# Residual buffers, the first tile's chain and the last tiles' banks in the output stage of an attention and feed-forward layer

### What does this kernel compute?

```python
# _layernorm: (x - mean) / sqrt(var + 1e-5), no gain, no bias
def attn(x):                       # per batch, 16 heads of 128
    q, k, v = x @ Wq + bq, x @ Wk + bk, x @ Wv + bv
    probs = softmax(q @ k.T * 128 ** -0.5 + causal)
    return (probs @ v) @ Wo + bo
def ffn(x):                        # per token
    scale = max(max(abs(x)), 1e-7) / 127
    q = clip(round(x / scale), -128, 127)
    return float16((q @ weight.T) * scale * w_scale + bias)
x = x + _layernorm(attn(_layernorm(x)))
x = x + _layernorm(ffn(_layernorm(x)))
```

### What does the change do?

- x1 has four buffers. The load for tile j+2 is issued after the store of tile j-2 has landed; tile 3's load waits for no store.
- The transposed tile `qx` has one buffer (and two for the last two tiles, in the place of Wo's columns). The transpose of tile j waits for f(j-1).
- GpSimd adds the feed-forward bias in four parts of 512 columns, each after its own eviction, where it added 2048 columns at once. Its last residual of tile NQ-2 goes to VectorE.
- The first tile's norm, residual, second norm and scale stand on VectorE between the evictions of the second tile's Wo product (`o_out(4)` to `o_out(7)`), ahead of the last softmax inversion. ScalarE's norm of tile 0 stands ahead of its last copies of values.
- The row of Wo's bias is loaded in head H-2, where it was head H-1.
- The last tile's feed-forward product goes to banks 0 to 3 and no longer waits for the evictions of the tile before it; tile NQ-2's product is evicted into a place of its own, `fo1`.

```diff
@@ -344,13 +344,17 @@
         ysb = [at("ysb%d" % p, [128, 512], F32, A + 8 * KB * p + even) for p in range(2)]
         x1 = [at("x1_0", [128, C], F32, A), at("x1_1", [128, C], F32, A + 8 * KB),
-              at("x1_2", [128, C], F32, A + 24 * KB)]
+              at("x1_2", [128, C], F32, A + 24 * KB), at("x1_3", [128, C], F32, A + 56 * KB)]
         wrk = at("wrk", [128, C], F32, A + 16 * KB)
         yj = at("yj", [128, 2, H, 128], BF16, A + 32 * KB)
         bohl = at("bohl", [128, C], BF16, A + 40 * KB)
         qn = at("qn", [128, C], BF16, A + 44 * KB)
         fo = at("fo", [128, C], F32, A + 48 * KB)
-        qx = at("qx", [128, 2, KC, 128], BF16, A + 56 * KB)
+        qx0 = at("qx0", [128, KC, 128], BF16, A + 64 * KB)
+
+        late = base + 14 * KC * 512
+        qx1 = [at("qx1_%d" % i, [128, KC, 128], BF16, late + 4 * KB * i) for i in range(2)]
+        fo1 = at("fo1", [128, C], F32, late + 8 * KB)
         wsc = at("wsc", [128, C], F32, A + 68 * KB)
         fb = at("fb", [128, C], F32, A + 76 * KB)
         bof = at("bof", [128, C], F32, A + 68 * KB)
...
+
+        def qx(pl, j):
+
+            return qx1[j - pl.NQ + 2] if j >= pl.NQ - 2 else qx0
+
+        def ffn(pl, j):
+
+            return fo1 if j == pl.NQ - 2 else fo
         def tile_order(pl):
...
@@ -420,13 +432,25 @@
                              ).then_inc(S["yj%d" % (j % 2)], 16)
             def load_xc(j):
-                if j >= 3:
-                    w.wait_ge("out%d" % (j % 3), 16 * (j // 3))
+                if j >= 4:
+                    w.wait_ge("out%d" % (j % 4), 16 * (j // 4))
                 if j == 0:
                     w.wait_ge("y_ev", H * NC - 1)
                 t = pl.q0 + j
-                sp.dma_start(out=x1[j % 3][:, :], in_=x_seq[t * 128:(t + 1) * 128, :]
-                             ).then_inc(S["xc%d" % (j % 3)], 16)
+                sp.dma_start(out=x1[j % 4][:, :], in_=x_seq[t * 128:(t + 1) * 128, :]
+                             ).then_inc(S["xc%d" % (j % 4)], 16)
+
+            def transpose(j):
+
+                w.wait_ge("qn_ok", j + 1)
+                if j >= NQ - 2:
+                    w.wait_ge("o_mm", 4 * NQ)
+                elif j >= 1:
+                    w.wait_ge("f_mm", 4 * j)
+                else:
+                    w.wait_ge("y_ev", H * NC)
+                sp.dma_start_transpose(out=qx(pl, j)[:, :, :], in_=qn[:, :]
+                                       ).then_inc(S["qx%d" % (j % 2)], 16)
             def load_x(t):
                 if t >= 3:
...
@@ -471,7 +495,7 @@
             for h in range(H):
                 if h >= 1 and h + 1 < H:
                     load_v(sp, w, pl, h + 1)
-                if h == H - 1:
+                if h == H - 2:
                     w.wait_ge("job_mm", pl.kq_end[H - 2])
                     sp.dma_start(out=bof[0:1, :], in_=bo_row).then_inc(S["bo_in"], 16)
                     sp.dma_start(out=bof[32:33, :], in_=bo_row).then_inc(S["bo_in"], 16)
...
@@ -493,32 +517,32 @@
             for i in range(4):
                 w.wait_ge("ys%d" % i, 16 * len(range(i, H * NC, 4)))
             load_xc(2)
+            w.wait_ge("den_mm", H * pl.NB)
+            load_xc(3)
             w.wait_ge("ln2", 1)
             sp.dma_start(out=wsc[:, :], in_=wsc_b).then_inc(S["cw_in"], 16)
-            for j in range(1, NQ + 2):
-                if j <= NQ:
-                    w.wait_ge("qn_ok", j)
-                    if j >= 3:
-                        w.wait_ge("f_mm", 4 * (j - 2))
-                    sp.dma_start_transpose(out=qx[:, (j - 1) % 2, :, :], in_=qn[:, :]
-                                           ).then_inc(S["qx%d" % ((j - 1) % 2)], 16)
+            for j in range(1, NQ):
+                if j + 2 < NQ:
+                    load_y(j + 2)
+                transpose(j - 1)
                 if j == 1:
                     w.wait_ge("ln2", 2)
                     sp.dma_start(out=fb[:, :], in_=fbias_b).then_inc(S["cf_in"], 16)
-                if j >= 3:
-                    store_out(sp, w, j - 3)
-                    if j < NQ:
-                        load_xc(j)
-                if j + 2 < NQ:
-                    load_y(j + 2)
+                if j == NQ - 1:
+                    transpose(j)
+                if j >= 2:
+                    store_out(sp, w, j - 2)
+                if 2 <= j < NQ - 2:
+                    load_xc(j + 2)
+            store_out(sp, w, NQ - 2)
             for n in range(4):
                 w.wait_ge("tl_ok", n + 1)
                 sp.dma_start(out=out_t[(NQ - 1) * 128:NQ * 128, n * 512:(n + 1) * 512],
-                             in_=x1[(NQ - 1) % 3][:, n * 512:(n + 1) * 512]
+                             in_=x1[(NQ - 1) % 4][:, n * 512:(n + 1) * 512]
                              ).then_inc(S["out_l"], 16)
             w.wait_ge("out_l", 64)
-            for i in range(3):
-                w.wait_ge("out%d" % i, 16 * len(range(i, NQ - 1, 3)))
+            for i in range(4):
+                w.wait_ge("out%d" % i, 16 * len(range(i, NQ - 1, 4)))
         def load_v(sp, w, pl, h):
             g, p = h // 4, h % 2
...
@@ -636,12 +660,11 @@
             w.wait_ge("bo_ok", 1)
             w.wait_ge("cf_in", 16)
             for j in range(pl.NQ - 1):
-                w.wait_ge("f_ev", 4 * j + 4)
-                g.tensor_tensor(fo[:, :], fo[:, :], fb[:, :], ALU.add).then_inc(S["fb_ok"], 1)
-            j = pl.NQ - 2
-            w.wait_ge("ln4", j + 1)
-            g.tensor_tensor(x1[j % 3][:, :], fo[:, :], x1[j % 3][:, :], ALU.add
-                            ).then_inc(S["res_ok"], 1)
+                for n in range(4):
+                    part = ffn(pl, j)[:, n * 512:(n + 1) * 512]
+                    w.wait_ge("f_ev", 4 * j + n + 1)
+                    g.tensor_tensor(part, part, fb[:, n * 512:(n + 1) * 512], ALU.add
+                                    ).then_inc(S["fb_ok"], 1)
         def tensor_program(pe, pl):
...
@@ -850,12 +873,15 @@
                         w.wait_ge("lo_ok", H * NC)
                         w.wait_ge("misc_rd", len(pl.misc))
                         w.wait_ge("job_ev", pl.kq_end[H - 1] + 8)
+                    if j == NQ - 1:
+                        w.wait_ge("ln2", NQ)
                     for n in range(4):
                         w.wait_ge("w8%d" % n, 16)
-                        if j >= 1:
+                        if 1 <= j < NQ - 1:
                             w.wait_ge("f_ev", 4 * (j - 1) + n + 1)
                         for kc in range(KC):
-                            mm = pe.matmul(ps[:, 4 + n, :], qx[:, j % 2, kc, :], w8_cols(n, kc),
+                            mm = pe.matmul(ps[:, n if j == NQ - 1 else 4 + n, :],
+                                           qx(pl, j)[:, kc, :], w8_cols(n, kc),
                                            start=(kc == 0), stop=(kc == KC - 1))
                         mm.then_inc(S["f_mm"], 1)
...
@@ -935,10 +962,6 @@
                     i += 1
                 if j < NQ:
                     deviation(i)
-                    if j == 0:
-                        for s in range(H * N, H * N + LAG + 1):
-                            if pl.copy_due(s):
-                                copy_values(*pl.copy_due(s))
                     w.wait_ge("nm_c", i + 1)
                     if j >= 1:
                         w.wait_ge("qn_ok", j)
@@ -947,11 +970,15 @@
                         w.wait_ge("job_ev", pl.kq_end[H - 1] + 4 * j + 4)
                     a.activation(wrk[:, :], src, AF.Identity, bias=c_nm[:, i % 4:i % 4 + 1],
                                  scale=c_rs[:, i % 4:i % 4 + 1]).then_inc(S["ln2"], 1)
+                    if j == 0:
+                        for s in range(H * N, H * N + LAG + 1):
+                            if pl.copy_due(s):
+                                copy_values(*pl.copy_due(s))
                     i += 1
                     deviation(i)
                     w.wait_ge("nm_c", i + 1)
                     w.wait_ge("x1_ok", j + 1)
-                    a.activation(wrk[:, :], x1[j % 3][:, :], AF.Identity,
+                    a.activation(wrk[:, :], x1[j % 4][:, :], AF.Identity,
                                  bias=c_nm[:, i % 4:i % 4 + 1],
                                  scale=c_rs[:, i % 4:i % 4 + 1]).then_inc(S["ln3"], 1)
                     i += 1
...
@@ -1161,8 +1188,8 @@
             for i in range(4):
                 w.wait_ge("vs%d" % i, 16 * len(range(i, NG * NK, 4)))
-            for s in range(H * N + END + 1):
-                if 1 <= s <= H * N:
...
@@ -1180,9 +1207,6 @@
                 for jj in range(8):
                     if s - 1 - (H - 1) * N == pl.o_done[jj]:
                         o_out(jj)
-                if s == H * N + 1:
-                    w.wait_ge("bn_o", 4)
-                    norm_end(bn_o[0], 0, "c")
             def quant_scale(j):
@@ -1199,6 +1223,8 @@
                 w.wait_ge("qt_ok", j + 1)
                 if j >= 1:
```

(133 more changed lines are left out.)

### Where does the old version spend its time?

One profiled execution on the slowest core, in us unless ns is written; L12 is line 12 of the kernel. 1 busy time (PEld: TensorE's weight loads), 2 busy tenths in 40 slices (PEclk: granted clock), 3 DMA queues, 4 the chain that ended last, 5 costly groups with the idle time before them and its releaser, 6 DMA issues.

```text
span 2356.6 us, 35267 instructions; the slowest of 8 cores (2241.6 to 2356.6 us)
## 1 busy us (share of the span) xinstructions
PE 2123.3 (90%) x11037; PEld 980.3 (42%) x11252; DVE 1395.3 (59%) x2485; ACT 995.2 (42%) x1437; POOL 239.5 (10%) x385
## 2 busy tenths in 40 slices
PE   4799999999999999999999999969798888888884
PEld 2454444444444444444444444424333333333332
DVE  4552312666666666666666666655666566566666
ACT  4540001655655556555655565554322222222222
POOL 0000100011100111011101110130010111011012
PEclk8999999999999999999999999989899999999997
DMA  8634121011101110111111110842223322322221
GB/s 229 195 126 101 41 62 52 11 40 40 37 11 40 40 39 17 32 40 41 25 25 40 40 37 11 165 171 79 73 96 108 95 75 99 107 76 89 104 90 64
DMA packets 167392, 168.67 MB, mean 72 GB/s; under 512 B 135842, under 2 KB 146594, under 8 KB 158498
## 3 DMA queue, kind: packets, MB, share of 16 engines
q1 hardware_dynamic: 157412, 124.38, 17.1%
q0 software_dynamic: 9792, 41.95, 8.7%
HBM read 140.61 MB, written 44.04 MB: 78 GB/s over the span
## 4 chain that ended last, share of the span: by engine, by line
PE 55%; DVE 18%; DMA 10%; issue 8%; ACT 7%; DVEq 1%; POOL 0%; ACTq 0%; SPq 0%; POOLq 0%
PE ps L685 21%; PE ps L672 11%; PE ps L720 8%; PE ps L737 7%; DVE bn L1008 5%; DMA x<-x_seq 4%; DMA out<-x 3%; PE ps L751 3%; DVE rb L1112 2%; DVE d_am L1190 2%; ACT wrk L954 2%; ACT wrk L919 2%; DVE x L1222 2%; ACT fo L926 2%; DVE rb L1110 2%
## 5 line engine op out<-in xcount | busy, mean ns | idle before, releaser
L907 ACT ACTIVATE P<-ps,negb 128x512 bf16<-128x512 f32 (+2 forms) x1104 | 677.8, 617 | 500.8 <-PE ps L720 490.1
L685 PE MATMUL ps<-xT,wqk 128*128 128x384 bf16 (+1 forms) x2996 | 739.2, 353 | 3.5
L685 PEld LDWEIGHTS ps<-xT,wqk 128*128 128x128 bf16 x3072 | 297.3, 98 | 261.1 <-issue 4.8
L720 PE MATMUL ps<-kq 128*128 128x512 bf16 (+2 forms) x1086 | 377.6, 348 | 11.6 <-ACT P L907 10.0
L737 PE MATMUL ps<-P,v_sb 128*128 128x512 bf16 (+3 forms) x1073 | 368.4, 346 | 13.2 <-DVE P L1090 10.9
L858 PE MATMUL ps<-xT,qx 128*128 128x512 bf16 x1317 | 300.0, 386 | 26.3 <-DVE fo L1211 15.5
L672 PE MATMUL ps<-wv,xT 128*128 128x512 bf16 x1312 | 299.8, 387 | 7.6 <-DMA wv<-wv_p 5.8
L844 PE MATMUL ps<-xT,yj 128*128 128x512 bf16 x1191 | 294.2, 400 | 1.8 <-issue 0.7
L858 PEld LDWEIGHTS ps<-xT,qx 128*128 128x128 bf16 x1344 | 133.2, 99 | 190.2 <-issue 37.0
L672 PEld LDWEIGHTS ps<-wv,xT 128*128 128x128 bf16 x1344 | 132.6, 99 | 166.1 <-issue 17.9
L1043 DVE TENSOR_SCALAR kq<-ps,bqk 128x384 bf16<-128x384 f32 (+1 forms) x192 | 131.0, 682 | 102.6 <-PE ps L685 101.4
(11 more groups left out here) (92 smaller groups left out, 1640.6 us busy)
## 6 DMA issues: line engine op xcount, KB each, us to landing
xin<-x_seq SPq DMA_DIRECT2D x21, 1024.0 KB, 6.3
x<-x_seq SPq DMA_DIRECT2D x21, 1024.0 KB, 5.2
out<-x SPq DMA_DIRECT2D x20, 1024.0 KB, 3.9
v_g<-vst SPq DMA_DIRECT2D x84, 128.0 KB, 1.7
v_sb<-v_g SPq DMA_DIRECT2D x16, 672.0 KB, 4.7
yj<-yt_h SPq DMA_DIRECT2D x21, 512.0 KB, 6.0
wv<-wv_p POOLq DMA_DIRECT2D x16, 512.0 KB, 10.1
wqk<-wq_p POOLq DMA_DIRECT2D x16, 512.0 KB, 5.2
```

The costliest lines, as they stand in the source:

```text
L685: mm = pe.matmul(ps[:, JOB + job % 2, 0:n * 128], wqk[p][:, 0 if kind == "q" else 1, kc, :], xt_cols(pl, a, n, kc), start=(kc == 0), stop= ...
L720: pe.matmul(ps[:, S_BANK + s % 2, q0 * 128:n * 128], k_cols(pl, h, kt, 1), q_cols(pl, h, a + q0, n - q0), start=True, stop=True).then_inc( ...
L907: a.activation(P[:, s % RP, q0 * 128:m], ps[:, S_BANK + s % 2, q0 * 128:m], AF.Exp, bias=negb[:, k:k + 1], scale=SCALE).then_inc(S["exp_ok ...
```

### How long did it take before?

| what | value |
|---|---|
| time, median of 3 runs | 2356.14 us (2350.99 to 2596.06) |
| profiled execution: its own time, its span | 2358.25 us, 2356.6 us |
| spans of the even cores (21 tiles) | 2349.9, 2356.6, 2337.5, 2350.4 us |
| spans of the odd cores (11 tiles) | 2241.6, 2250.5, 2243.4, 2244.5 us |
| TensorE / VectorE / ScalarE / GpSimd busy over the span | 90% / 59% / 42% / 10% |
| TensorE busy in 1740 to 2340 us, of 600 us | 513.9 us, granted clock of 20 us stretches 0.76 to 1.00 |
| VectorE busy in 1740 to 2340 us | 366.4 us |
| loads of x1 for tile 3 and tile 20 are issued at | 1711.41 us and 2290.79 us |
| TensorE from o(j+1) to the end of f(j-1), without a wait | 1713.77 to 1742.4 us |

### What was expected?

The prediction took VectorE's and ScalarE's serial chain, with x1's load waiting for an older store, to bound the output stage's round. Gains of 55 + 4 + 5 + 7 = 71 us took 2356 to 2285 us, range 2264 to 2312.

### What happened to the run time?

Change in run time: -3.3%.

The changed kernel takes 2280.69 us (median of 4 runs, 2272.45 to 2342.93), the kernel before 2356.78 us beside it. Some executions run in a slower state, with a lower granted clock on the cores of one die or of both (2342.93 us at 0.94 on the slowest core here); the medians count them and the ratios leave them out. The ratio is 0.9673, with a 95% interval of 0.9631 to 0.9716: 3.3% faster. The profiled execution took 2282.92 us, with a span of 2281.3 us; the even cores' spans are 2266.5, 2281.3, 2267.1 and 2270.8 us, the odd ones' 2200.1 to 2210.7 us.

What follows compares the result with a forecast made beforehand.

Steps and rivals of the forecast that it cites:

- The rounds: Output stage: a fourth x1 buffer removes 3.4 of VectorE's 5.0 us load wait per round, some 60 us in 18 rounds.
- The 5 us taken off for TensorE's throttled stretches: Output stage: TensorE still fits a round of about 30.7 us, but only barely when throttled, so 5 us less gain.
- The single transposed buffer: Output stage: one buffer for qx costs nothing, since the transpose has all of o(j+1), over 14 us, to land.
- The bias row: Start of output stage: loading Wo's bias row earlier removes TensorE's 8.0 us wait, less some VectorE time; 4 us net.
- The first tile's chain: Start: tile 0's chain ends sooner, taking most of the 9.4 us transpose wait; last inversion holds o(2); 5 us net.
- The end: Last tiles: last f loses its 10.0 us wait, a held VectorE operation goes from 4.4 to 0.7 us; 7 us gain.
- The way to the other side: Each bias quarter holds VectorE for 1.1 us: 20 tiles lose 4.5 us each, 90 us, time 2375; slower by over 2%: 0.03.
- The sum: Whole kernel: gains of 55 + 4 + 5 + 7 = 71 us, from 2356 to 2285 us.

### Why was the prediction right?

The forecast was 2285 us (2264 to 2312), the time 2280.69 us. The main cause of the gain is that the load of the residual tile x1 left the serial chain of the output stage.

- **The rounds (forecast: 60 us, less 5 us).** Before, VectorE waited 5.0 us in each of 18 rounds for the load of x1, which could start only when the store of an older tile had landed. Of these 5.0 us, by the forecast, 1.6 us would remain as a wait for ScalarE; 1.7 us did. The 18 rounds fell from 612.7 to 552.1 us, 60.6 us: 34.04 to 30.67 us a round. With three buffers put back alone in the changed kernel the wait for the load was there again (5.4 us a round), the round was 34.4 us and the time 2344.9 us.
- **The 5 us taken off for TensorE's throttled stretches** were a wrong step. The forecast had TensorE fit "only barely", and it was busy for 440.8 of 460.2 us. But with half of its feed-forward products left out, at a granted clock of 0.89 in place of 0.97, 15 rounds took 460.0 us beside 460.2 us. The round is set by the chain of VectorE and ScalarE (in the rounds VectorE waits for ScalarE alone, but for waits of 0.5 us in all), and none of its gain was lost to TensorE.
- **The single transposed buffer (forecast: free)** was free in the rounds: TensorE waits for a transpose in none of the middle ones, though the transpose now lands 8.3 us after its issue, 3.7 us before. At the end TensorE waits 6.2 us in two waits for a transpose, where before it had none; the 8.4 us at the start were 9.4 before.
- **The bias row (forecast: 4 us net)** gave 5.0 us by the trace when changed alone. The times put it at 0.9979 of the kernel before, some 5 us, with an interval that reaches no gain (0.9956 to 1.0002). In the changed kernel the stretch is 7.0 us shorter, but there it differs by up to 4 us between executions of kernels that agree in this part.
- **The first tile's chain (forecast: 5 us net)** gave 5.3 us up to the first store. The mechanism was only half as forecast. The wait for the first transpose hardly shrank (9.4 to 8.4 us), and the late inversion added 5.4 us of wait, so that the first feed-forward product began later, at 1665.8 and not 1661.6 us. What became earlier is VectorE's chain: its first evictions came at 1672.7, before at 1680.4 us. The parts of this stretch weren't undone one by one.
- **The end (forecast: 7 us, for TensorE's 10.0 us wait and VectorE's held operation)** gave 7.0 us, but by other terms, so that the match is luck. With the banks and places undone alone TensorE waited 10.9 us and the end grew by 2.3 us; with the bias again in one operation it grew by 4.2 us, since VectorE's norm of the last tile but one waited 4.8 us for GpSimd. The forecast saw no use in the quarters, and they are the larger of the two. GpSimd's last residual, which held VectorE's bias operation for 3.7 us, was not put back alone: what its move to VectorE gave is not shown.
- **The way to the other side**, a hold of VectorE by each quarter, did not come: with quarters and with the whole operation the round is 30.67 us.
- **The sum.** By the medians the gain was 76 us and the forecast 71. In the two traces the terms are 60.6, 7.0, 5.3 and 7.0 us, less 4.6 us in the stretch before the last head, about which the forecast has no term and which differs by up to 10.5 us between executions of the same code. The nearness of the total is in part luck; the 60.6 us of the rounds isn't.

The hold itself is real, in both directions. Before, a VectorE operation of 0.69 us took 4.43 us beside GpSimd's last residual:

```profile
2336.46 4.50 POOL L643 TENSOR_TENSOR x<-fo,x 128x2048 f32<-128x2048 f32 x1 [8.86 <-ACT fo L926]
```

In the changed kernel four quarters near the end take 7.08 us, beside a VectorE residual of 2.29 us, against 4.94 us for the same four where no such operation ran. The timeline of the changed kernel:

```profile
2248.35 7.08 POOL L666 TENSOR_TENSOR fo<-fo,fb 128x512 f32<-128x512 f32 x4 [10.58 <-DVE fo L1237]
2249.56 2.29 DVE L1258 TENSOR_TENSOR x<-fo,x 128x2048 f32<-128x2048 f32 x1 [0.69 <-ACT fo L952]
...
2255.53 0.69 DVE L1035 BATCH_NORM_STATS2 bn<-fo 128x6 f32<-128x512 f32 x1 [0.53 <-POOL fo L666]
```

The Trainium skill, page "SBUF — State Buffer", section "SBUF: two separate sides", says that a VectorE operation with two inputs in SBUF and a GpSimd operation that reads SBUF exclude each other for the whole of an instruction; these rows agree (3.7 and 2.1 us longer). In the rounds the quarters take 1.26 us each and fall into VectorE's waits or beside operations of another kind, which take as long as in the kernel before: evictions from PSUM (0.75 us), four statistics (2.46 us) and the reduction (2.29 us).

### What carries over to other kernels?

Where a buffer is stored and loaded again within one round of a serial chain, count the store, the load and their issue as part of the chain: one more buffer takes them all out, and the gain is the wait less what the next producer still needs (5.0 less 1.7 us here, a round). Before a share is taken off for another engine, ask whether it is in the chain at all: its clock and its idle time say nothing of that (TensorE was busy for 96% of the rounds here, and they took as long with half of its feed-forward work). And an engine's longest idle time near the end need not be what the end waits for: TensorE's wait of 10 us was worth 2.3 us, a wait of VectorE of 4.8 us was worth 4.2.

### What did the runs show of the hardware?

A DMA transpose that was issued soon behind loads held the issuing queue for longer and landed later. Of the transposed tile's DMA in the kernel before, the answer for the tile:

```profile
L503 SPq DMA_TRANSPOSE qx<-qn x21: 1409/1602/3547, 1657.4 to 2311.7; - x21
...
DMA to landing us min/median/max: 3.6/3.7/5.7
```

and in the changed kernel, where in 16 of the 21 tiles it follows the issue of the load of yj, right behind that of x1, by 0.5 to 2.8 us:

```profile
L452 SPq DMA_TRANSPOSE qx<-qn x21: 1575/5193/11691, 1651.7 to 2243.3; - x21
...
DMA to landing us min/median/max: 3.6/8.2/13.7
```

The issue alone takes 5.2 us (median) where it took 1.6 us, and up to 11.7 us behind three 1024 KB loads, one more for the scales and a 512 KB one. Where it came 5.8 us behind the load of yj, it took 1.6 us here too. The queue issues nothing else in that time. How much of this is the queue and how much the load on the DMA engines was not measured.
